# Later q1 fetch, fewer shared-expert steps beside the first peaks, earlier weight splits in the last stage of a fused two-layer kernel

**Profiler page.** One profiled execution on the slowest core, in us unless ns is written; L12 is line 12 of the kernel. 1 busy time (PEld: TensorE's weight loads), 2 busy tenths in 40 slices (PEclk: granted clock), 3 DMA queues, 4 the chain that ended last, 5 costly groups with the idle time before them and its releaser, 6 DMA issues.

```text
span 1268.6 us, 17757 instructions
## 1 busy us (share of the span) xinstructions
PE 1063.4 (84%) x5713; PEld 770.4 (61%) x5713; DVE 802.0 (63%) x1988; ACT 732.5 (58%) x1447; POOL 357.1 (28%) x313
## 2 busy tenths in 40 slices
PE   3788888888876788998899868778989989999988
PEld 2344444444444677876688756646766767767567
DVE  4568778777777654555654476566676676765443
ACT  1998888898964335665665432344455445544542
POOL 2000000000000004777777420204253342423223
PEclk9788888898877998999999979868999999999998
DMA  6554535442120305889887352230232132220000
GB/s 152 122 134 138 141 80 156 133 113 71 51 104 33 141 18 149 210 197 226 215 208 187 52 158 65 71 98 1 77 87 86 26 102 58 64 70 1 20 17 17
DMA packets 97404, 128.44 MB, mean 101 GB/s; under 512 B 26976, under 2 KB 69344, under 8 KB 97056
## 3 DMA queue, kind: packets, MB, share of 16 engines
q1 hardware_dynamic: 83312, 106.91, 29.3%
q0 software_dynamic: 12288, 18.88, 8.2%
q10 hardware_dynamic: 1712, 1.51, 0.6%
HBM read 66.15 MB, written 30.70 MB: 76 GB/s over the span
## 4 chain that ended last, share of the span: by engine, by line
PE 52%; DVE 21%; ACT 14%; issue 7%; DMA 3%; SPq 2%; POOL 1%; ACTq 1%; DVEq 0%; POOLq 0%
PE psum L1055 5%; PE psum L882 5%; PE psum L1040 5%; PE psum L898 4%; PE psum L789 4%; PE psum L958 3%; PE psum L917 3%; PE psum L765 3%; ACT weights L1115 3%; PE psum L987 3%; PE psum L967 3%; ACT weights L1111 2%; PE psum L784 2%; DVE stats L1318 2%; DVE peaks L1694 2%
## 5 line engine op out<-in xcount | busy, mean ns | idle before, releaser
L1793 POOL TENSOR_SCALAR vareps<-moments 128x4 f32<-128x4 f32 x32 | 10.4, 326 | 556.9 <-DVE moments L1321 556.9
L765 PE MATMUL psum<-q_stack,k_stack 96*128 96x512 f32 (+1 forms) x256 | 128.3, 528 | 43.7 <-DVE weights L1439 20.8
L1255 ACT ACTIVATE weights<-psum 128x512 f32<-128x512 f32 x160 | 94.0, 595 | 86.9 <-PE psum L765 78.1
L1439 DVE SCALAR_TENSOR_TENSOR weights<-psum,weights 128x512 f32<-128x512 f32 x160 | 102.9, 681 | 50.7 <-ACT weights L1119 50.4
L1694 DVE TENSOR_REDUCE peaks<-psum 128x2 f32<-128x308 f32 x256 | 107.0, 468 | 16.6 <-PE psum L989 16.1
L1838 POOL TENSOR_TENSOR hidden<-hidden_whole,hidden 128x512 fp32r<-128x512 f32 x64 | 82.3, 1285 | 121.9 <-DVE hidden L1742 121.9
L1813 POOL DMA_INDIRECT expert_sums<-made,sum_rows x64 | 102.5, 1601 | 44.5 <-DVE made L1664 26.8
L987 PE MATMUL psum<-k_stack,q_stack 96*128 96x256 f32 x256 | 85.7, 382 | 34.4 <-DVE peaks L1694 24.7
L882 PE MATMUL psum<-feat_parts,w_shared_up 128*128 128x512 f32 x384 | 101.1, 415 | 7.1 <-ACT shared_silu L1166 2.8
L1111 ACT ACTIVATE weights<-psum 128x512 f32<-128x512 f32 x160 | 89.2, 598 | 24.2 <-issue 14.0
L1055 PE MATMUL psum<-w_con_high,hidden 128*128 128x256 f32 x512 | 101.8, 297 | 0.0
(11 more groups left out here) (201 smaller groups left out, 2478.8 us busy)
## 6 DMA issues: line engine op xcount, KB each, us to landing
expert_w<-in_expert_w SPq DMA_DIRECT2D x64, 384.0 KB
q_stack<-q_stage SPq DMA_DIRECT2D x96, 128.0 KB, 2.4
q_stack<-q_stage SPq DMA_DIRECT2D x192, 64.0 KB, 2.0
expert_sums<-zeros SPq DMA_DIRECT2D x6, 1408.0 KB, 7.8
fetched<-expert_sums SPq DMA_DIRECT2D x16, 512.0 KB, 4.5
rows_scratch<-rows SPq DMA_DIRECT2D x8, 640.0 KB, 3.2
k_raw<-in_k SPq DMA_DIRECT2D x16, 300.0 KB
x<-in_x SPq DMA_DIRECT2D x8, 512.0 KB, 4.6
```

What stands on the lines that cost most here:

```text
L765: T.matmul(to, k[0:row, head_at(head), :], q[0:row, head // 2, :], start=True, stop=True).then_inc(scored, 1)
L1255: A.activation(weights1[n % 6][:, :], score_bank[n % 2], ACT.Exp).then_inc(exped, 1)
L1439: V.scalar_tensor_tensor(weights[n % 9][:, :], score_bank[n % 5], 1.0, weights[n % 9][:, :], ALU.add, ALU.max).then_inc(weighted, 1)
```

**Old kernel.**

- time, median of 3 runs: 1271.51 us (1270.4 to 1273.21)
- the profiled execution: time, span: 1270.4 us, 1268.6 us
- mean granted clock of TensorE: 0.919
- TensorE busy: 1063.4 us (84%)
- VectorE busy: 802.0 us (63%)
- ScalarE busy: 732.5 us (58%)
- GpSimd busy: 357.1 us (28%)
- chain that ended last: TensorE 52%, VectorE 21%, ScalarE 14%, issue 7%, DMA 3%

**Task.**

```python
x = x + jnp.tanh(g_xattn[0]) * _L0_xattn_ref(_layernorm(x, axis=-1), ctx_1024, Wq, bq, Wk, bk, Wv, bv, Wo, bo)
x = x + jnp.tanh(g_ffn[0]) * _L0_ffn_ref(_layernorm(x, axis=-1), ...)      # y (top-8 experts) + shared
x = x + jnp.tanh(g_xattn[1]) * _L1_xattn_ref(_layernorm(x, axis=-1), ctx_1024, ctx_1024)
x = x + jnp.tanh(g_ffn[1]) * _L1_ffn_ref(_layernorm(x, axis=-1), W_exp, b_exp, up_weights, up_bias, down_weights, W_con, b_con, down_bias)

# _L1_xattn_ref, by head
scores = jnp.einsum('bhqd,bhkd->bhqk', qh, kh)
weights = jax.nn.softmax(scores, axis=-1)
out = jnp.einsum('bhqk,bhkd->bhqd', weights, vh)
```

**Change tried.** It moves units of the last stage's plan; none is added or taken away. The fetch of half 1 is issued after the 24 sends of half 0, not before its normalization. The statistics of half 1 stand after peak unit 3 and not 4. Between the peaks of half 0 stand 3 late steps (after units 5, 9, 13), not 7 (after 1, 3, 5, 7, 9, 11, 13), so that four more follow in chunks 2 to 5. The peaks of half 1 go one to each of chunks 0 to 15, not two to each of chunks 8 to 11. All weight splits go into half 0 (chunks 7, 9, 12, 14, 16, 17, not 13, 15, 17, 30, 31, 32), the four `split_up` ahead of the two `split_con`.

```diff
-PEAKS_SECOND = (0, 1, 2, 3, 4, 5, 6, 7, 8, 8, 9, 9, 10, 10, 11, 11)
-
-
-SPLITS = (("split_up", 0), ("split_up", 2), ("split_con", 0), ("split_up", 4), ("split_up", 6), ("split_con", 4))
-SPLIT_AT, VALUES_AT = (13, 15, 17, 30, 31, 32), 8
-
-LATE_AT = (1, 3, 5, 7, 9, 11, 13)
+PEAKS_SECOND = tuple(range(HT * PAIRS // 2))
+
+UP_AT, CON_AT, VALUES_AT = (7, 9, 12, 14), (16, 17), 8
+
+LATE_AT = (5, 9, 13)
...
     late.step()
-    plan += [("add_experts", 0, i) for i in range(SUMS)] + [("fetch", 1)] + norm_units("q1", 0)[:2]
+    plan += [("add_experts", 0, i) for i in range(SUMS)] + norm_units("q1", 0)[:2]
     late.step()
...
     plan += [("turn_q1", 0)] + [("send_q1", 0, two) for two in range(PAIRS // 2)]
     late.step()
-    plan += [("load_v1", 0), ("key_split1", 0, 2), ("key_split1", 0, 3)]
+    plan += [("fetch", 1), ("load_v1", 0), ("key_split1", 0, 2), ("key_split1", 0, 3)]
     plan += [("add_experts", 1, i) for i in range(SUMS)]
-    beside_peaks = {4: norm_units("q1", 1)[:2], 7: norm_units("q1", 1)[2:],
+    beside_peaks = {3: norm_units("q1", 1)[:2], 7: norm_units("q1", 1)[2:],
                     9: [("turn_q1", 1)] + [("send_q1", 1, two) for two in range(PAIRS // 2)]}
...
         if h == 0:
-            assert c < SPLIT_AT[0] or not late.steps
+            assert c < UP_AT[0] or not late.steps
+            plan += [("split_up", 2 * i) for i, at in enumerate(UP_AT) if c == at]
+            plan += [("split_con", 4 * i) for i, at in enumerate(CON_AT) if c == at]
             if c == VALUES_AT:
                 plan += [("clear_v1", 1), ("load_v1", 1)]
-        plan += [part for part, at in zip(SPLITS, SPLIT_AT) if n == at]
         plan += beside(h, c)
```

More of the change, by code:

```diff
@@ L1035, in up @@
                 if h == 0 and k % 2 == 0:
-                    T.wait_ge(con_split, SPLITS.index(("split_up", k)) + 1)
+                    T.wait_ge(con_split, k // 2 + 1)
                 T.wait_ge(*wide.vacant(key))
@@ L1046, in out_part @@
                 if h == 0 and k == 0:
-                    T.wait_ge(con_split, SPLITS.index(("split_con", BURST * b)) + 1)
+                    T.wait_ge(con_split, 4 + b + 1)
                 T.wait_ge(hid_split, n + 1)
@@ L1720, in split_up @@
                 cols = slice(q * P, (q + 2) * P)
-                V.wait_ge(w_rounded, SPLITS.index(("split_up", q)) + 1)
+                V.wait_ge(w_rounded, q // 2 + 1)
                 V.tensor_tensor(up_parts[1][:, :, cols], w_up[:, :, cols], up_hi[:, :, cols].bitcast(F32),
@@ L1725, in split_con @@
             def split_con(q):
-                V.wait_ge(w_rounded, SPLITS.index(("split_con", q)) + 1)
+                V.wait_ge(w_rounded, 4 + q // 4 + 1)
                 V.tensor_tensor(con_parts[1][:, q:q + 4, :], w_con[:, q:q + 4, :], con_hi[:, q:q + 4, :].bitcast(F32),
```

**Effect.** Change in run time: +1.1%.

The changed kernel took 1283.78 us (median of 4 runs, 1282.21 to 1287.77), the kernel before 1271.16 us beside it: a ratio of 1.0113, 95% interval 1.0084 to 1.0143. It is 12.6 us slower. The profiled execution took 1287.01 us, 3.2 us above that median, with a span of 1285.2 us, 16.6 us longer than the span before; two more executions, not in the median either, took 1289.02 and 1289.04 us.

What follows compares the result with a forecast made beforehand. The prediction took the head of the last stage to be bound by a chain of single steps, not a busy engine. Its terms, 4 + 9 + 2 - 2, about 13 us less some slack, gave 1283 us, range 1268 to 1294.

Steps and rivals of the forecast that it cites:

- The sends of half 0 start 4.2 us sooner, near 745 us: Head of the last stage: normalization of half 0 without GpSimd's adds beside it gains about 4.2 us.
- The fetch of half 1 is issued near 760 us and its adds end near 770: Sync queue: fetch stands behind half 0's sends (15.15 us), lands some 5 us later, then two adds (4.96 us).
- VectorE waits some 14 us at the statistics of half 1: Peak loop: VectorE arrives near 756 us and waits some 14 us, TensorE idle behind it, its clock falling.
- The sends of half 1 start near 782 us and the scores near 801.5: End of the peak loop: about 12 us of work from 770, then sends; first scores 4 us later than before.
- Three late steps more among the chunks, 9 us, and about 2 us for table loads: Chunks: three more late steps of 3.00 us, 9 us, plus ScalarE table loads, some 2 us net.
- The size of the table loads in that term: Chunks: silu of the late steps between exponentials brings ScalarE table loads, some 2 us net.
- The wait before chunk 20 changes little: Before chunk 20: peaks of half 1 end later, yet the wait there should change little.
- The splits taken out of chunks 30 to 32 give back 2 us: Chunks 30 to 32: taking the weight splits out gives back about 2 us.
- The way to a faster kernel: VectorE's wait overlaps needed work, moved steps fill TensorE's idle time around the chunks: about 1266 us; chance of faster 0.14.

**Why the prediction was right.**

The prediction was 1283 us, 12 us slower; the kernel took 1283.78 us, 12.6 us slower. Its mechanism held in the main, but one term was too small, one gain was not shown, and that the total came so close is in part luck.

The main cause is that four late steps of the shared expert were moved out of the peak loop (from the first fetch of the last stage to the first scores), three of them into chunks 0 to 19 (from the first scores to those of half 1), where they filled none of TensorE's idle time, while the peak loop, which they left, could not shorten because the fetch of half 1 had been put behind the 24 sends of half 0. The loop grew from 67.49 to 70.49 us and the chunks from 46.04 to 61.94 us. With both moves alone the kernel was slower by a ratio of 1.0117, and the whole change by 1.0113. With only the late steps moved it was 1.0019, with only the fetch moved 1.0054, and with the late steps put back in the changed kernel 1.0062. The statistics of half 1 went up by one peak unit together with the fetch each time, so their share is not separated.

- **The sends of half 0 start 4.2 us sooner, near 745 us.** Right: the normalization beside GpSimd's adds took 5.58 us, without them 1.38 us, and the sends started at 745.38 us, 3.6 us sooner in the span and 4.2 us sooner counted from the first fetch of the stage. The Trainium skill, Advanced Engine Details and Errata, VectorE Performance Modes, says that VectorE's second SBUF port is shared with GpSimd, so that two-port VectorE instructions and GpSimd's hold each other up; the two durations agree with it.
- **The fetch of half 1 is issued near 760 us and its adds end near 770.** Right: issued at 760.57, the adds ended at 769.70 us.
- **VectorE waits some 14 us at the statistics of half 1.** Right: it waited 14.96 us, and TensorE 15.94 us behind it.
- **The sends of half 1 start near 782 us and the scores near 801.5.** Right: 781.05 and 800.85 us. The scores came 3.6 us later in the span, 3.0 us counted from the first fetch of the stage, where 4 were predicted.
- **Three late steps more among the chunks, 9 us, and about 2 us for table loads.** Right in kind, too small: chunks 0 to 19 grew by 15.9 us, not 11. The trace gives the parts. The three up steps took 5.32, 3.01 and 3.02 us, together 11.35 us: the first ran behind TensorE's wait for the peaks, at a granted clock of 0.50, the others at 1.00. With the late steps moved alone the same three took 2.90, 3.00 and 3.01 us, close to the predicted 9. TensorE then waited 2.62 us for exponentials that stood behind the table loads, and the two down steps took 5.36 and 3.11 us, where the kernel before took 4.43 and 3.11. From chunk 9's scores on the stretch was 0.85 us longer (30.44 against 29.59 us), which the spread peaks and the earlier splits cost and the prediction put at nothing. That is 11.35 + 2.62 + 0.93 + 0.85, or 15.75 of the 15.9 us (0.93 is what the two down steps took more).
- **The size of the table loads in that term** (a load stands wherever ScalarE changes between silu and exponential). Open, above the predicted 2 us. Replacing the silu by a copy removed four of the five loads and the 2.62 us wait, and the profile's chunks took 55.41 us, 6.53 us less; 1.22 us of that lies in an up step that ran ahead of the four loads. So the loads cost between the 2.62 us of the wait and 5.3 us in the traces, and the time of that kernel, 1.0110, shows no gain.
- **The wait before chunk 20 changes little.** Right: 5.01 us, before 4.56.
- **The splits taken out of chunks 30 to 32 give back 2 us.** Not shown. The rest of the span, from the first scores of half 1 on, did get 2.9 us shorter (425.32 to 422.41), but it also took 422.79 to 423.14 us in the three kernels that left the splits in place and moved the late steps, the fetch, or both. The four kernels without splits there took 421.24 to 422.78 us, so by their averages the gain is about 0.8 us, and the earlier splits cost some 2 us in chunks 9 to 19 (31.54 us with the peaks of half 1 put back, 29.57 with late steps and fetch moved alone).
- **The way to a faster kernel, that the moved steps fill idle time.** It failed: with the late steps moved alone TensorE's idle time in chunks 0 to 19 did not shrink, it rose from 11.37 to 13.54 us.

That the sum came within 1 us is in part luck. In the profiles the terms are 3.0 + 15.9 - 2.9, or 16.0 us, where 4 + 11 - 2, or 13, were predicted; the medians differ by 12.6 us only, as the profiled execution of the changed kernel was 3.2 us above its median and that of the kernel before 0.8 us below. The stretch ahead of the last stage differed by up to 9 us between profiles of kernels that share it.

The Trainium skill, ScalarE: Activation LUTs, What ACT_TABLE_LOAD costs, gives about 1283 ns for a load and about 2.66 us in all for a switch with its drain. The 1.28 us load agrees; the whole switch does not. The silu ended at 811.00 us and the exponential began at 812.31, so a switch took 1.31 us here, and that measurement decides.

**What to carry to other kernels.**

Work that fills a wait costs less than its duration where it stands; before moving it, look for idle time of the same engine at the new place. Here four late steps of about 3 us each lengthened the peak loop by only 7.1 us, and three of them among the chunks cost 11.9 us. A load moved behind a long row of DMA issues in the same queue is late by the whole row (15.15 us here) and by whatever the row itself waits for: the fetch was issued 23.9 us later, from 736.63 to 760.57 us. So trace what waits for it before gaining 4.2 us elsewhere. Two moves in one change can hide each other: the gain from an emptier loop shrank from 7.1 to 4.7 us once another input of the loop came late.

**What the runs showed that was not expected.**

The price of a short wait of TensorE was not the same each time. Four of the kernels have the same 2.62 us wait for the exponentials ahead of the same down step of 24 matmuls. The step took 5.36 us in the changed kernel (granted clock 0.51), 5.07 us with the late steps moved alone, 4.62 us with late steps and fetch moved (0.63), and 3.13 us with the peaks of half 1 put back (1.00). So a single profile can differ by 2 us at this place for the clock alone. Moving the fetch alone cost 8.6 us in the peak loop where 4 were expected: with VectorE waiting 13.31 us, TensorE stood idle for 11.13 us, the next late step started 6.7 us later than before, and it took 5.03 us at a granted clock of 0.55 where it had taken 3.12 us.
